# Graph-transformer layer: edge tables made while x loads, node pass without keys and values, linear attention done two tiles at a time inside the edge loop

### What is the reference?

```python
xn = _layernorm(x)                                   # x: 6250 x 256, 206250 edges sorted by dst
# graph attention
h = (xn @ W.T).reshape(n, 8, 32)
alpha = einsum('ehd,hd->eh', h[src], a_src) + einsum('ehd,hd->eh', h[dst], a_dst)
alpha = alpha + sum(relu(edge_attr @ edge_W.T + edge_b) * h[dst], axis=-1)
alpha = where(alpha >= 0, alpha, 0.2 * alpha)
ex = exp(alpha - segment_max(alpha, dst)[dst])
attn = ex / maximum(segment_sum(ex, dst)[dst], 1e-10)
gnn = segment_sum(h[src] * attn[..., None], dst).reshape(n, 256) + bias
# linear attention, 4 heads of 32
q, k, v = split(xn @ W_qkv);  q = q * 32 ** -0.5;  k = softmax(k, over the 6250 nodes)
context = einsum('bhld,bhle->bhde', k, v)
mix = einsum('bhde,bhld->bhle', context, q) @ W_out + b_out
x = x + gnn + mix
# two of eight experts, chosen once for all nodes, then a layer norm
x = x + ffn(_layernorm(x))
```

### Which lines change?

- The edge tables (`nat_*`, columns, breaks) are made first, while x loads; the three bf16 parts of the edge attributes are made and stored by POOL (before, ACT and DVE made them), during the node pass.
- The statistics of x are taken four tiles at a time between the tiles of the node pass. The node pass makes no keys and values, keeps no copy of the turned tile, uses four banks for its products, stores two tiles at a time, and the second bf16 part is cast on ACT (before, DVE).
- POOL begins the gathers once the stores of the node pass have landed. The first state of `state_table` is written by the same SP queue, after the node rows and before the first window loads.
- The linear attention moves into the steps of the edge loop, two tiles a step. In 25 steps a pair is normalised again, turned, stored to a table in DRAM and its keys' largest values are taken. In 25 steps keys and values of a pair are made from the table's tiles, exponentials taken and the context added up. Four steps fold the weights. In 25 further steps the mix is added to X. The bias and the negated largest key go into the products as rows of their own.
- Two banks are shared: bank 5 holds turned tiles, keys and values, or the mix; bank 6, the bank of the message sums, holds the small products between two groups.

```diff
...
+        def steps_of(eng, pair):
+
+            pair(0, {}, dict(hs=("turn", 0)))
+            with eng.Fori(1, 13) as i:
+                pair(i, dict(ss=("keys", 2 * i - 2), held=("turn", 2 * i - 2), hs=("turn", 2 * i - 1)),
+                     dict(ss=("keys", 2 * i - 1), held=("turn", 2 * i - 1), hs=("turn", 2 * i)))
+            pair(13, dict(ss=("keys", SL - 1), held=("turn", SL - 1)), dict(ss=("row", 0), hs=("kv", 0)))
+            with eng.Fori(14, 26) as i:
+                pair(i, dict(ss=("ctx", 2 * i - 28), held=("kv", 2 * i - 28), hs=("kv", 2 * i - 27)),
+                     dict(ss=("ctx", 2 * i - 27), held=("kv", 2 * i - 27), hs=("kv", 2 * i - 26)))
+            pair(26, dict(ss=("ctx", SL - 1), held=("kv", SL - 1)), dict(ss=("fold", 0)))
+            pair(27, dict(ss=("fold", 1)), dict(ss=("fold", 2)))
+            pair(28, dict(ss=("fold", 3)), dict(hs=("mix", 0)))
+            with eng.Fori(29, 53) as i:
+                pair(i, dict(held=("mix", i - 29)), dict(hs=("mix", i - 28)))
+            pair(53, dict(held=("mix", SL - 1)), {})
+
+        assert SL == 25 and G // 2 - 1 == 54
...
+            sp.dma_start(loc_table, nat_loc16[:, 0:GE]).then_inc(f_tab, 16)
+            sp.dma_start(break_table, nat_new[:, :]).then_inc(f_tab, 16)
+
+            for q in range(NT // 2):
+                node_rows = node_table[q * PT:(q + 1) * PT, :].rearrange("(b p) c -> p b c", p=T)
+                window_rows = window_table[q * PT:(q + 1) * PT, :].rearrange("(b p) c -> p b c", p=T)
+                sp.wait_ge(s_hrow, 2 * q + 2)
+                for rows in SPLIT:
+                    sp.dma_start(node_rows[rows, :, :], hrow[rows, q % 2, :, :]).then_inc(s_hst[q % 2], 16)
+                sp.wait_ge(s_wp, 2 * q + 2)
+                sp.wait_ge(s_wb, 2 * q + 2)
+                sp.wait_ge(s_wd, 2 * q + 2)
+                for rows in SPLIT:
+                    sp.dma_start(window_rows[rows, :, :], wrow[rows, q % 2, :, :]).then_inc(f_wst[q % 2], 16)
+
             for rows in SPLIT:
                 sp.dma_start(state_table.rearrange("(t p) c -> p t c", p=T)[rows, :, :],
                              init_row[rows, :].unsqueeze(1).broadcast_to([rows.stop - rows.start, NT + 2, SR])
                              ).then_inc(s_initst, 16)
+            for n in range(NP):
...
+            def keep_turned(s):
+
+                sp.wait_ge(m_hr, h_of(("turn", s)) + 2)
+                sp.dma_start(xnT_table[:, :, bass.ds(s * PT, PT)], xs).then_inc(m_tab, 16)
+
+            def fetch_turned(kind, s):
+
+                sp.wait_ge(m_hw, h_of((kind, s)) + 1)
+                sp.dma_start(xs, xnT_table[:, :, bass.ds(s * PT, PT)]).then_inc(m_xl, 16)
...
+                def step(i, par, hs=None, ss=None, held=None):
+                    load(2 * i + par + 2, par)
+                    sp.wait_ge(f_G[par], 16 * J * i + 16 * J)
+                    load_sources(2 * i + par + 2, par)
+                    load_breaks(2 * i + par + 2, par)
+                    if ss == ("row", 0):
+                        first_fetch()
+                    if hs and hs[0] != "turn":
+                        fetch_turned(*hs)
+                    store(2 * i + par, par)
+                    if hs and hs[0] == "turn":
+                        keep_turned(hs[1])
+
...
+            def part_of(n):
+                po.tensor_copy(nat_part[n].rearrange("g (c e) -> g c e", c=3),
+                               nat_ea[:, :].rearrange("g (e c) -> g c e", c=3)).then_inc(f_sp, 1)
+                po.wait_ge(f_sp, n + 1)
+                po.dma_start(attr_table[:, 3 * n:3 * n + 3, :].rearrange("g c e -> g (c e)"),
+                             nat_part[n]).then_inc(f_part[n], 16)
+
+            def rest_of(n):
+                po.tensor_tensor(nat_ea[:, :].rearrange("g (e c) -> g c e", c=3),
+                                 nat_ea[:, :].rearrange("g (e c) -> g c e", c=3),
+                                 nat_part[n].rearrange("g (c e) -> g c e", c=3), ALU.subtract).then_inc(f_res, 1)
+                po.wait_ge(f_res, n + 1)
+
+            po.wait_ge(f_nat[3], 16)
+            part_of(0)
+            rest_of(0)
+            part_of(1)
+            rest_of(1)
+            po.wait_ge(f_part[0], 16)
...
+            def node_rows(t):
+                pe.wait_ge(s_xnTs, t + 1)
+                if t >= 4:
+                    pe.wait_ge(s_hrow, t - 3)
+                for k in range(KC):
+                    mm = pe.matmul(bank[2 + t % 4][0:T, 0:HR], xnTs[:, t % 2, k, :], Wnode[:, k, :],
+                                   start=(k == 0), stop=(k == KC - 1))
+                mm.then_inc(s_rows, 1)
...
+            def turn_pair(s):
+                pe.wait_ge(m_xn, 2 * s + 2)
+                pe.wait_ge(m_hr, h_of(("turn", s)) + 1)
+                for k in range(KC):
+                    for b in range(2):
+                        mm = pe.transpose(hbank[:, k * PT + b * T:k * PT + (b + 1) * T], xn[:, b, k * K:(k + 1) * K],
+                                          ident[0:T, 0:T])
+                mm.then_inc(m_hw, 1)
+
+            def keys_values(s):
+                pe.wait_ge(m_xl, 16 * s + 16)
+                pe.wait_ge(m_nk, 1)
+                pe.wait_ge(m_hr, h_of(("kv", s)) + 1)
+                for b in range(2):
+                    for k in range(KC):
+                        pe.matmul(hbank[0:T, 2 * QK * b:2 * QK * (b + 1)], xs[:, k, b * T:(b + 1) * T],
+                                  Wqkv[:, k, QK:3 * QK], start=(k == 0), stop=False)
+                    mm = pe.matmul(hbank[0:T, 2 * QK * b:2 * QK * b + QK], ones[0:1, 0:T], nkmax[:, :],
+                                   start=False, stop=True)
+                mm.then_inc(m_hw, 1)
+
+            def mix_pair(s):
+                pe.wait_ge(m_xl, 16 * SL + 16 * s + 16)
+                pe.wait_ge(m_sr, s_of(("fold", FOLDS - 1)) + 2)
+                pe.wait_ge(m_hr, h_of(("mix", s)) + 1)
+                for b in range(2):
+                    for k in range(KC):
+                        pe.matmul(hbank[0:T, D * b:D * (b + 1)], xs[:, k, b * T:(b + 1) * T], Wmix[:, k, :],
+                                  start=(k == 0), stop=False)
+                    mm = pe.matmul(hbank[0:T, D * b:D * (b + 1)], ones[0:1, 0:T], bias_row[:, :], start=False, stop=True)
+                mm.then_inc(m_hw, 1)
+
+            def keys(s):
+                pe.wait_ge(m_hr, h_of(("turn", s)) + 2)
+                pe.wait_ge(m_sr, s_of(("keys", s)) + 1)
+                for k in range(KC):
+                    mm = pe.matmul(sbank[:, 0:PT], Wqkv[:, k, QK:2 * QK], xs[:, k, :], start=(k == 0), stop=(k == KC - 1))
+                mm.then_inc(m_sw, 1)
...
+            def context(s):
+                pe.wait_ge(m_ke, s + 1)
+                pe.wait_ge(m_hr, h_of(("kv", s)) + 2)
+                pe.wait_ge(m_sr, s_of(("ctx", s)) + 1)
+                for b in range(2):
+                    mm = pe.matmul(sbank[:, 0:QK + 1], kx[:, b, :], vx[:, b, :], start=(b == 0), stop=(b == 1))
+                mm.then_inc(m_sw, 1)
...
+                        if u == 1 and held is not None:
+                            pe.wait_ge(m_hr, h_of(held) + 2)
                         if gx is not None and u:
                             tiles(gx, px, kx, u)
                         if gx is not None and u == U - 1 and not last:
                             tiles(gx + 1, 1 - px, kx + px, 0)
+                        if u == U - 1 and hs is not None:
+                            write_h(hs)
                         if gy is not None and u == 0:
                             scores_to_rows(gy)
                         if gy is not None and u == 1:
                             ends_to_row(gy)
                         if gy is not None and u == 2:
                             into_to_columns(gy)
+                        if u == 2 and ss is not None:
+                            pe.wait_ge(f_P, gy + 1)
+                            write_s(ss)
                         if gy is not None and u == 3:
                             maxima_to_edges(gy)
                         for piece in range(VN):
...
+            def second_part(t):
+                ac.wait_ge(s_wa, t + 1)
+                ac.activation(wrow[:, t // 2 % 2, t % 2, HD:2 * HD], wres[:, t % 2, :], ACT.Copy).then_inc(s_wb, 1)
+
+            stage(0)
+            for t in range(NT):
+                if t + 1 < NT:
+                    stage(t + 1)
+                h_row(t)
+                if t:
+                    second_part(t - 1)
+                if t % XT == 2 and t // XT + 2 < XP:
+                    root(t // XT + 2)
...
+            def read_turned(s):
+                ac.wait_ge(m_hw, h_of(("turn", s)) + 2)
+                ac.wait_ge(m_sw, s_of(("keys", s)) + 1)
+                ac.wait_ge(m_tab, 16 * s + 16)
+                ac.activation(xs[:, :, :], hbank[:, 0:KC * PT].rearrange("p (k e) -> p k e", k=KC),
+                              ACT.Copy).then_inc(m_hr, 1)
+
```

(162 more changed lines are left out.)

661 lines of the change are left out of this document (282 added, 379 removed).

### What does the profiler show before the change?

The page is one execution under the profiler, slowest core; times in us unless marked ns, Lnnn a source line. Parts: engine busy times, 40 slices in busy tenths (PEclk is TensorE's granted clock), DMA queues, the critical chain, the costliest instruction groups (busy, mean ns, idle before and its releaser), DMA issues.

```text
span 3548.5 us, 60939 instructions
## 1 busy us (share of the span) xinstructions
PE 2644.7 (75%) x10478; PEld 1697.3 (48%) x10478; DVE 2638.5 (74%) x5850; ACT 1708.3 (48%) x4267; POOL 2193.8 (62%) x1786
## 2 busy tenths in 40 slices
PE   3775477777777777777777777777777777179998
PEld 2564244444444444444444444444444444178887
DVE  6846588888888888888888888888888888634445
ACT  1322455555555555555555555555555555034443
POOL 1101578888888888888888888888888887300000
PEclk9967577787787778778777877877787787559999
DMA  5351455555555555555555555555555554300000
GB/s 128 117 148 40 124 128 135 131 128 133 134 128 130 136 131 128 134 133 129 130 135 131 128 133 134 128 131 135 131 128 134 134 127 119 80 24 18 17 17 20
DMA packets 402690, 401.53 MB, mean 113 GB/s; under 512 B 204278, under 2 KB 335937, under 8 KB 402229
## 3 DMA queue, kind: packets, MB, share of 16 engines
q0 software_dynamic: 211200, 226.32, 26.2%
q1 hardware_dynamic: 191469, 174.98, 18.8%
HBM read 348.04 MB, written 50.44 MB: 112 GB/s over the span
## 4 chain that ended last, share of the span: by engine, by line
PE 40%; DVE 33%; issue 14%; ACT 7%; DVEq 2%; DMA 2%; SPq 1%; ACTq 0%; POOL 0%; POOLq 0%
PE bank L1007 18%; DVE early L1524 8%; DVE shared L1597 7%; ACT early L1177 6%; DVE early L1518 4%; PE encP L968 4%; PE hdP L1089 2%; PE bank L1089 2%; PE encP L1078 2%; PE bank L1010 2%; PE hdP L1078 2%; PE bank L999 2%; DVE early L1582 1%; PE encP L910 1%; DVE early L1556 1%
## 5 line engine op out<-in xcount | busy, mean ns | idle before, releaser
L767 POOL DMA_INDIRECT shared<-node_table,src_g x1650 | 2118.7, 1284 | 543.4 <-issue 528.0
L1007 PE MATMUL bank<-shared 125*128 125x264 f32 x3300 | 988.4, 449 | 139.2 <-DVE shared L1597 138.9
L1518 DVE TENSOR_TENSOR early<-early,hdP 125x528 f32<-125x528 f32 x880 | 585.5, 665 | 360.0 <-ACT early L1177 359.2
L1007 PEld LDWEIGHTS bank<-shared 125*128 125x128 f32 x3300 | 679.1, 217 | 343.7 <-DVE shared L1597 230.2
L1177 ACT ACTIVATE early<-encP 125x528 f32<-125x528 f32 x880 | 506.2, 575 | 675.1 <-PE encP L968 673.5
L1524 DVE TENSOR_REDUCE early<-early 125x16 f32<-125x528 f32 x880 | 581.4, 661 | 0.0
L968 PE MATMUL encP<-WencP,xnT 21*125 21x264 bf16 x1650 | 450.0, 356 | 126.7 <-ACT early L1177 59.5
L1184 ACT ACTIVATE shared<-iota_w,xnT 125x128 f32<-125x128 f32 x1650 | 533.9, 388 | 0.0
L1597 DVE TENSOR_TENSOR shared<-shared 125x768 f32<-125x768 f32 x550 | 521.0, 948 | 0.5 <-ACT shared L1202 0.5
L972 PE MATMUL hdP<-xnT,MT_mem 126*125 126x264 bf16 x1650 | 454.2, 360 | 0.0
L968 PEld LDWEIGHTS encP<-WencP,xnT 21*125 21x125 bf16 x1650 | 189.7, 158 | 393.4 <-issue 213.2
(11 more groups left out here) (296 smaller groups left out, 3080.5 us busy)
## 6 DMA issues: line engine op xcount, KB each, us to landing
xnT<-loc_table SPq DMA_DIRECT2D x110, 461.4 KB
xnT<-window_table SPq DMA_DIRECT2D x550, 65.0 KB
shared<-node_table,src_g POOLq DMA_INDIRECT x1650
state_table<-early SPq DMA_DIRECT2D x110, 132.0 KB, 2.6
window_table<-early SPq DMA_DIRECT2D x50, 173.2 KB
early<-break_table SPq DMA_DIRECT2D x110, 62.5 KB
state_table<-MT_mem SPq DMA_DIRECT2D x1, 6188.0 KB
node_table<-early SPq DMA_DIRECT2D x50, 119.0 KB
```

The costliest lines, as they stand in the source:

```text
L767: po.indirect_dma_start(out=Gr[:, par, j, :], out_offset=None, in_=node_table, in_offset=bass.IndirectOffsetOnAxis(ap=src_g[:, par, j:j + ...
L1007: mm = pe.matmul(sums[:, 0:HD], M[:, py, j, :], Gr[:, py, j, 0:HD], start=(j == 0), stop=False)
L1518: ve.tensor_tensor(pr[:, u % 2, 0:count, :], er[:, u % 2, 0:count, :], hdP[0:T, 2 * (u % 2):2 * (u % 2) + count, 0:HD], ALU.mult).then_inc ...
```

### How long did it take before?

| | before |
|---|---|
| time, median of 3 (us) | 3551.63 (3551.08 to 3553.07) |
| profiled execution (us) | 3550.3, span 3548.5 |
| PE busy | 2644.7 us (75%) |
| DVE busy | 2638.5 us (74%) |
| ACT busy | 1708.3 us (48%) |
| POOL busy | 2193.8 us (62%) |
| granted PE clock, 0 to 200 us / 500 to 3000 us | 1.00 / 0.79 of full |
| DMA | 401.53 MB, mean 113 GB/s |

### What was expected?

The prediction took the loop start plus 110 groups of about 23.9 us, chained through PE, DVE and ACT, as the bound. Its terms, -187 + 180 - 15, gave about -22 us: 3530 us, range 3480 to 3585.

### Did it help?

Change in run time: +9.0%.

| | before | changed |
|---|---|---|
| time, median of 4 (us) | 3552.35 (3551.08 to 3555.04) | 3869.60 (3862.49 to 3883.57) |
| ratio | | 1.0897, 95% interval 1.0881 to 1.0913 |
| profiled execution, span (us) | 3548.5 | 3881.8 |
| PE / DVE / POOL busy | 2644.7 / 2638.5 / 2193.8 | 2995.6 / 2614.7 / 2191.9 |
| granted PE clock, 1000 to 1750 us | 0.79 | 0.71 |

The change is 317 us slower. In the two profiled executions the difference of 333.3 us comes from three stretches, read with the product that ends each group's sums (`e0` times `crow`): it first starts at 340.61 us (434.16 before) and last at 3362.07 us (3031.95 before).

A forecast was written before the change was run, and what follows sets the result against it.

The forecast's parts named there:

- The saving: Ahead of the edge loop: attention stage, mix and tables nearly all leave the path; about 187 us saved.
- the two terms of the loop: In the edge loop: about 180 us of added work, and about 15 us returned by a clock held up.
- The step that named the chain of the loop: Edge loop: 110 groups of about 23.9 us, chain of waits through PE, DVE and ACT, lengthened by late PE work.
- The price of the products: Edge loop steps: 25 at 1.8, 25 at 2.7, 25 at 2.6 and four at 1 us, about 180 us added.
- The clock: First message piece, at half clock: PE work added ahead may hold the clock up in part, returning about 15 us.
- The start: Ahead of the loop: node pass at 2.4 us per tile ends near 180 us, first message product at about 235.
- The strongest way to the other side: Loads wait out the state store, added PE and DVE work exposed at half clock: 60 us more, 3590 us; slower 0.29.

The follow-up runs named there:

- e0: Not a run but a name of code: the product `e0` times `crow` ends each group's sums, first at 340.61 us (434.16 before).

### Why was the prediction wrong?

The forecast was 3530 us, faster, from three terms: 187 us saved ahead of the loop, 180 us added in it, 15 us given back by the clock. Measured was 3869.6 us against 3552.35 us, 9% slower. The saving came out at half, and the two terms of the loop together were 259 us too low.

**The main cause.** The edge loop became 424 us longer (3021.5 us for 2597.8 us between the first and the last group's sums), and the largest part, 212 us, comes from a cycle through the SP queue that had about 2 us to spare: sums copied, state stored and landed, next group's loads issued and landed, DVE's spread and the messages, sums. The added products stand ahead of the last messages, inside that cycle, and the 250 KB fetch of each turned tile stands in its DMA queue, where in the step read from the trace it lands 19.95 us after the copy, though the last messages, which the mix has to precede, began after 18.7 us in the kernel before. Long steps of 31 to 36 us result, in which PE waits for a load or the fetch and much of the work behind it runs at the lower clock (18 message records in 6.2 us for 4.2). With the nine loads issued ahead of the state store, the fetch right behind it, and nothing computed less, the kernel took 3668.5 us, 201 us less (212 us less in the loop), the long steps were gone, and no DMA stood on the loop's chain. With the fetches left out and the order kept it took 3707.2 us. Of the other 212 us of the loop 154 are the attention's own work on PE, DVE and ACT, and 57 stay when the attention is left out of the loop altogether (2655.1 us); the cause of these 57 is open. These shares are differences between single profiled executions, and two executions with the same loop differed by 25 us.

**The step that named the chain of the loop.** The prediction took the chain of waits, PE, DVE and ACT, as the only one, and priced each insertion by its length on PE. It didn't ask what else turns once per group with little slack. The kernel before showed it: the state store at 2013.8 us, the location load at 2018.0 us, its landing about 4 us later, its use at 2024.0 us. Products forecast at 2.5 to 2.9 us and the wait for a fetch that stands behind nine loads go beyond these 2 us.

**The price of the products.** As a lone term it was nearly right. Where the cycle is out of the way (the nine loads issued ahead of the store), a step with keys and values costs 3.3 us more than 23.9 and was forecast at 2.7; with the mix 3.2 us, with 0.2 us in its neighbour, and was forecast at 2.6; turning 1.6 us for 1.8. That gives 210 us for the 180 forecast. It holds the open excess of the loop without attention, though: counted from that loop's 24.4 us a group the work costs 154 us, with 2.7 us for keys and values, 2.2 for the mix and 1.1 for turning.

**The clock.** The forecast had it hold up through added PE work, and return 15 us. It went the other way: the granted clock of the loop fell from 0.79 to 0.71 (1000 to 1750 us), and to 0.75 with the loads ahead of the store. In the long step read from the trace PE had stood idle 1.3 us for the fetch before the clock fell, and the lower level met part of the mix and of the 18 records behind it. The Trainium skill, TensorE: Matmul & The Clock Gate, on how the clock oscillates in real kernels, describes short bursts of products between waits for DMA, with each burst starting at the lower clock. The trace agrees only in part: the first four mix records after the wait took 1.13 us, at the full clock, the next four 1.79 us, and the 18 message records 6.2 us for 4.2. No run here shows why the loop without any attention also stays at 0.73 to 0.74 and 24.4 us a group, which is 57 us of the 424.

**The start.** 187 us were forecast as saved and 93.6 us came (the first message product at 329.1 us for 422.7). The missing 93 us, in order of size:

- The first node product came at 109.3 us, where the forecast (a node pass of 50 tiles at 2.4 us that ends near 180 us) has it at about 60. For 32 us of this DVE stood still while POOL made the bf16 parts: with two casts and two subtractions of POOL left out, the first node product came at 77.4 us, the first sums ended 34.3 us earlier and DVE's copy of eight elements took 0.17 us for 6.77. The Trainium skill, SBUF — State Buffer, in its section on the two sides of SBUF, says that DVE in some modes and POOL take a shared port pair as an exclusive lock for a whole instruction, and that the loser is blocked; the trace agrees, as each stalled DVE instruction ends with POOL's. Some 17 us remain. The weight loads on ACT's queue, two of which held it for 15.2 and 16.5 us, stand on the chain up to 51.7 us, where POOL begins to spread the attention vectors; in the kernel before, with these loads on SP's queue, POOL began that at 17.9 us. They were not tried apart.
- The node pass took 2.96 us a tile and was forecast at 2.4, 28 us in all. DVE, off which the forecast took work, was idle two fifths of the time (busy 88.9 of 148 us), waiting for ACT (54.8 us in front of one of its lines). The engines hand a tile on one after another, and PE ran at a granted clock of 0.79 (1.00 in the node pass of the kernel before). So less work on DVE did not shorten a tile (2.96 us for 2.8 before). This is read from the trace alone; no run tried it.
- From the end of the node pass to the first message product passed 72 us for the 55 forecast; the first state's store held SP for 16.9 us on the chain, ahead of the window loads, which is as much as the 17 us missing here. Its place was seen and its price was not.

**The strongest way to the other side** was forecast as the state store waited out and the added work exposed at the half clock, for 3590 us. Both are seen, the second in part. It was priced at 60 us, where the loop alone came out 259 us over its forecast (424 us for 165): the slower clock was priced as a surcharge on products, and the waits for DMA in the loop were not priced at all.

### What carries over to other kernels?

In a software-pipelined loop, list every cycle that turns once per step, the DMA queue's own order included (result, store, landing, next loads, first use), and write beside each its slack. Work or transfers added to a cycle beyond its slack cost in full, and here the products behind their waits ran in part at the lower clock. When a wait is removed and the time stays, look at what ends last next: moving one load ahead of another only moved the wait, while taking all loads out from behind the store, with the fetch first behind it, removed it.

### What did the runs show of the hardware?

- DVE and POOL at the same time: three DVE normalisations of 125x256 float took 21.14 us beside POOL's cast and subtraction on SBUF (13.1, 7.7 and 0.4 us); in the run with one bf16 part, which leaves two casts and two subtractions of POOL out, 14 of them took 5.6 us (403 ns each).
- The PE clock inside one group: the same 18 records of 264 columns took 4.2 us with the loads issued ahead of the store and 6.2 or 6.4 us in the two long steps shown, in which PE had waited for the fetch or DVE for the location load. In the step with the fetch the granted clock was 1.00 over 2122 to 2125 us, right around the wait, and 0.50 over 2128 to 2132 us.
- A location load of 461 KB stands on the chain of the kernel before with 3.9, 4.2 and once 7.1 us from issue to landing, and on the chain of the kernel that issues it right behind a 250 KB fetch 46 times with 5.7 to 7.5 us. It also took 6.7 to 7.4 us eight times in the kernel without any fetch, so the fetch is not the only thing that delays it.
- The first state's store, 6.9 MB from SBUF in rows of 1088 bytes, is two DMA instructions. The first (6188 KB) held SP for 0.6 us, the second (718 KB) for 16.85 us.
